# A two-attention transformer block with experts: gate logits as extra columns, raw rows scattered early, finished rows scattered home

## The diff under test

The gate is linear, so its logits can be carried through the residual stream: the product of the raw row and the gate matrix with its mean taken out, `G - mean(G)`, is kept as eight extra columns beside the 128 features (`LW` = 136). Every product that adds to the residual stream gets eight columns more (`wqkv`, `wout`, `w2s`, `wo`, and the biases), computed once on the chip. A row record also holds the norm's mean and reciprocal deviation, the score and the token's number (`PW` = 140).

The class `Route` replaces the first part of the expert layer. The first 32 tiles (24 in the second layer) are routed and scattered, raw, inside the rounds of the layer before; the other 32 (40) are routed inside the expert phase, beside its first blocks. The expert loop is unrolled; it loads record rows, normalises them on VectorE, and after the second product adds bias, score and residual in place. Each finished block is scattered by the token's number directly to its final row (to `out` in the second layer, to a DRAM buffer `xres` in the first, which plain transfers bring back into SBUF). The gather and the addition of fetched rows are gone. Sixteen rounds of retention and fourteen of attention are unrolled where there were ten and four.

```diff
+LW = D + E
+MEAN, RSTD, SCORE, TOKEN, PW = LW, LW + 1, LW + 2, LW + 3, LW + 4
-NBLK = 2 * HBLK
+NBLK = NT + 2 * (E - 1)
...
+        route0 = Route(nc, buf, moe, sem, 0, 32)
+        route1 = Route(nc, buf, moe, sem, 1, 24)
...
+class Route:
...
+    def root(self, pool, g):
+        nc, row, moe = self.nc, self.buf["row"], self.moe
+        tiles, n = slice(8 * g, 8 * g + 8), 6 * g
...
+        nc.gpsimd.tensor_tensor(row[:, tiles, RSTD], moe["g_var"][:], self.buf["mhalf"][:, 0:8], ALU.pow).then_inc(self.rooted, 1)
+    def scatter(self, pool, k, first, count):
+        if first == self.parts[k].start:
+            pool.wait_ge(self.placed, k + 1)
+        for i in range(first, first + count):
+            pool.indirect_dma_start(self.moe["xdisp"][self.layer],
+                                    bass.IndirectOffsetOnAxis(ap=self.moe["posi"][:, i:i + 1], axis=0),
+                                    self.buf["row"][:, i, :], None).then_inc(self.scattered[k], 16)
+    def logits(self, dve, k):
...
+        dve.wait_ge(self.rooted, 2 * (self.parts[k].stop // 8))
+        self.then(dve, nc.vector.tensor_tensor(t1, row[:, tiles, D:LW], row[:, tiles, RSTD:RSTD + 1].to_broadcast([P, n, E]),
+                                               ALU.mult))
...
 def expert_layer
+        @block.sync
+            sp.wait_ge(route.scattered[0], 16 * route.count[0])
+            for j in range(NBLK):
+                if j >= XB:
+                    sp.wait_ge(y_sb, j - XB + 1)
+                if j == FIRST:
+                    sp.wait_ge(route.scattered[1], 16 * route.count[1])
+                sp.dma_start(xb[:, j % XB, :], moe["xdisp"][route.layer][j * P:(j + 1) * P, :]).then_inc(xl[j % XB], 16)
...
+        @block.gpsimd
+            def finished(j):
+                pool.wait_ge(y_sb, j + 1)
+                pool.indirect_dma_start(back["rows"], bass.IndirectOffsetOnAxis(ap=oi[:, j:j + 1], axis=0),
+                                        yo[:, j, 0:width], None, bounds_check=NT * P - 1,
+                                        oob_is_err=False).then_inc(back["out"][j >= FIRST], 16)
+            route.scatter(pool, 1, route.parts[1].start, route.count[1])
+            for j in range(NBLK):
+                finished(j)
...
+        @block.tensor
+            pe.wait_ge(route.mapped, 1)
+            if const:
+                for i in range(E * HC):
+                    last = nc.tensor.matmul(bank[7][:, i * E:(i + 1) * E], moe["w2T"][:, i, :], moe["G"][:],
+                                            start=True, stop=True)
+                last.then_inc(mix_ps, 1)
...
+        @block.vector
+            def normalise(j):
...
+                dve.wait_ge(xl[j % XB], 16 * (j // XB + 1))
+                nc.vector.tensor_scalar(xn[:, j % 2, :], x[:, 0:D], x[:, MEAN:MEAN + 1], x[:, RSTD:RSTD + 1],
+                                        ALU.subtract, ALU.mult).then_inc(normed, 1)
+            def biased(j):
...
+                nc.vector.tensor_tensor(yb[:, j % 2, 0:width], bank[4 + j % 2][:, 0:width],
+                                        moe["b2bc"][:, ds(e * LW, width)], ALU.add).then_inc(y_raw, 1)
+            def finish(j):
+                nc.vector.tensor_copy(oi[:, j:j + 1], x[:, TOKEN:PW])
+                dve.wait_ge(y_raw, j + 1)
+                nc.vector.scalar_tensor_tensor(yo[:, j, 0:width], yb[:, j % 2, 0:width], x[:, SCORE:SCORE + 1],
+                                               x[:, 0:width], ALU.mult, ALU.add).then_inc(y_sb, 1)
+            def routing(j):
+                if j == 0:
+                    route.scores(dve, 1)
+                if j == 3:
+                    route.take_counts(dve, 1, TOTALS, RANKS)
+                if j == 4:
+                    route.running(dve, 1)
+                if j == 6:
+                    route.places(dve, 1)
+                if j == 8:
+                    route.block_map(dve, 1)
+            route.logits(dve, 1)
+            route.choose(dve, 1)
+            dve.wait_ge(route.mapped, 1)
+            normalise(0)
+            normalise(1)
+            copy_xT(0)
+            for j in range(NBLK):
+                if j + 1 < NBLK:
+                    copy_xT(j + 1)
+                if j + 2 < NBLK:
+                    normalise(j + 2)
+                if j >= 2:
+                    biased(j - 2)
+                    finish(j - 2)
+                routing(j)
...
 def linear_attention
+                if known(b) and ROUTE_AT + 3 <= b < ROUTE_AT + 3 + route.count[0] // 4:
...
+                    route.scatter(pool, 0, 4 * (b - ROUTE_AT - 3), 4)
...
 def retention
+                if known(b) and ROUTE_AT + 4 <= b < ROUTE_AT + 4 + route.count[0] // 2:
+                    route.scatter(pool, 0, 2 * (b - ROUTE_AT - 4), 2)
+                if known(b) and b in (20, 24, 28):
+                    route.root(pool, (b - 20) // 4 + 3)
-            def add_fetched(k):
-                dve.wait_ge(fetched[k], 128)
-                for i in range(8):
-                    add_rows(nc, buf, moe, HT + 8 * k + i)
...
+def load_rows(sp, buf, route, back, k):
+    sp.wait_ge(back["out"][k], 16 * (route.count[k] + E - 1))
+    rows = back["rows"].rearrange("(p t) c -> p t c", t=NT)
+    for i in range(route.parts[k].start, route.parts[k].stop, 8):
+        sp.dma_start(buf["lin"][:, i:i + 8, :], rows[:, i:i + 8, :]).then_inc(back["loaded"][k], 16)
```

More of the change, by code:

```diff
@@ L111, in build @@
+        route0 = Route(nc, buf, moe, sem, 0, 32)
+        route1 = Route(nc, buf, moe, sem, 1, 24)
+        back = dict(rows=xres, out=[sem("rows_out0"), sem("rows_out1")], loaded=[sem("rows_in0"), sem("rows_in1")])
+        final = dict(rows=out.rearrange("p t d -> (p t) d"), out=[sem("final_out0"), sem("final_out1")])
         setup(nc, ap, buf, moe, bulk, sem)
         with phase(nc, "attention") as psem:
-            linear_attention(nc, ap, buf, moe, bulk, psem)
+            linear_attention(nc, ap, buf, moe, bulk, route0, psem)
@@ L263, in load_bulk @@
         sp.dma_start(moe["w1b"][:, :, HID:W1W], ap["b1"]).then_inc(bulk["w"], 16)
+        sp.dma_start(moe["w2T"][:], ap["w2T"]).then_inc(bulk["w"], 16)
     if part == 2:
         sp.dma_start(moe["U128"][:], ap["before"]).then_inc(bulk["w"], 16)
[L266 to L271, removed]
@@ new lines, in load_bulk, with linear_attention @@
+        sp.dma_start(moe["tok"][:], ap["token"]).then_inc(bulk["w"], 16)
+    if part in (3, 4, 5, 6):
+        layer, half = divmod(part - 3, 2)
+        for i in (range(0, ZCHUNKS // 2), range(ZCHUNKS // 2, ZCHUNKS))[half]:
+            sp.dma_start(moe["xdisp"][layer][i * ZBLK * P:(i + 1) * ZBLK * P, :].rearrange("(p r) d -> p (r d)", p=P),
+                         moe["zrow"][:].rearrange("p r d -> p (r d)")).then_inc(bulk["zero"][layer], 16)
+BULK_W = 16 * 9
+def linear_attention(nc, ap, buf, moe, bulk, route, sem):
+    bank, ident, lin = buf["bank"], buf["ident"], buf["lin"]
@@ L321, in rounds @@
                 body(b, b)
-            with eng.Fori(0, (NB - 6) // 2) as i:
+            with eng.Fori(0, (ROUTE_AT - 2) // 2) as i:
                 body(2 * i + 2, 0)
                 body(2 * i + 3, 1)
-            for b in range(NB - 4, NB):
+            for b in range(ROUTE_AT, NB):
                 body(b, b % 2)
@@ L359, in _ @@
             stack(1, 1, 1)
-            for part in range(5):
+            for part in range(7):
                 load_bulk(sp, ap, buf, moe, bulk, part)
-                if part < 4:
+                if part < 6:
                     stack(part + 2, part % 2, part // 2 + 2)
-            with sp.Fori(3, NB // 2) as i:
+            with sp.Fori(4, NB // 2) as i:
                 stack(2 * i, 0, i + 1)
                 stack(2 * i + 1, 1, i + 1)
-            sp.wait_ge(bulk["w"], 80)
-            sp.wait_ge(bulk["zero"], 16 * ZCHUNKS)
+            sp.wait_ge(bulk["w"], BULK_W)
+            sp.wait_ge(bulk["zero"][1], 16 * ZCHUNKS)
         @block.gpsimd
@@ L409, in _ @@
                 lower_parts(b)
+            gate_columns(0, 0)
             rounds(pool, body)
+            route.root(pool, 7)
         @block.tensor
@@ L471, in kv_transposes @@
                     pe.wait_ge(an_done, 2 * b)
+                if known(b) and b == ROUTE_AT + 2:
+                    pe.wait_ge(route.read, 2)
                 for g in range(4):
@@ L530, in body @@
                         back_transposes(b - 1, 1)
+                    if s == 10 and known(b) and b == ROUTE_AT + 2:
+                        pe.wait_ge(an_done, 2 * b)
+                        route.counts(pe, 0, TOTALS, RANKS)
                     if s == 11 and before:
@@ L548, in _ @@
                 values(b)
+            pe.wait_ge(mix_in, 48)
+            for i, side in enumerate((wout_n[:], wo_n[:, 0:P], wo_n[:, P:2 * P])):
+                nc.tensor.matmul(RING[0][:, i * E:(i + 1) * E], side, moe["G"][:], start=True, stop=True)
+            pe.wait_ge(g_copied, 2)
```

(172 more changed lines are left out.)

657 lines of the change are left out of this document (284 added, 373 removed).

## What the kernel has to compute

```python
def experts(x):                                  # x: normalised tokens, (8192, 128)
    xr = x @ wg_red.T                            # 16 columns
    wg_unit = wg / maximum(norm(wg, axis=1), 1e-4)
    gates = softmax(xr @ wg_unit.T, axis=1)      # 8 experts
    idx, scores = argmax(gates, 1), max(gates, 1)
    out = zeros_like(x)
    for e in range(8):
        h = gelu(x @ w1[e] + b1[e])              # 512 hidden
        out = out + (idx == e)[:, None] * (h @ w2[e] + b2[e])
    return out * scores[:, None]

x = x + linear_attention(layernorm(x))           # 16 heads of 8, 128 random features, W_out, b_out
x = x + experts(layernorm(x))
x = x + retention(layernorm(x))                  # 8 heads, keys of 16, values of 32, wo
x = x + experts(layernorm(x))
```

## Baseline

| | us |
|---|---|
| median of 3 runs | 1556.33 |
| lowest, highest | 1555.79, 1560.89 |
| profiled execution, its own time | 1556.35 |
| span of the profiled execution | 1554.6 |

### Profiler output for the unedited kernel

One profiled execution on the slowest core, in us unless ns is written; L12 is line 12 of the kernel. 1 busy time (PEld: TensorE's weight loads), 2 busy tenths in 40 slices (PEclk: granted clock), 3 DMA queues, 4 the chain that ended last, 5 costly groups with the idle time before them and its releaser, 6 DMA issues. The chain is left out here.

```text
span 1554.6 us, 40987 instructions
## 1 busy us (share of the span) xinstructions
PE 1211.3 (78%) x11057; PEld 927.3 (60%) x11058; DVE 1032.4 (66%) x2632; ACT 916.1 (59%) x2142; POOL 793.3 (51%) x1102
## 2 busy tenths in 40 slices
PE   3878787788788776579995776899999865799940
PEld 2444444444444435569995555688888655699940
DVE  1999999999999994522224466899999546222232
ACT  2999999999999982245552333455555422455520
POOL 5443343344334303671340588799999536713435
PEclk8999999999999995589997678899999955799985
DMA  4974333433443311166672344233443201666742
GB/s 94 248 236 79 63 71 69 73 61 71 74 67 67 68 19 34 44 204 201 205 223 81 95 95 109 76 116 116 121 118 117 67 2 43 201 207 206 224 145 95
DMA packets 187211, 175.15 MB, mean 113 GB/s; under 512 B 26368, under 2 KB 153744, under 8 KB 187024
## 3 DMA queue, kind: packets, MB, share of 16 engines
q1 hardware_dynamic: 156352, 116.35, 31.2%
q10 hardware_dynamic: 22608, 41.29, 7.2%
q0 software_dynamic: 8192, 16.79, 3.8%
HBM read 79.94 MB, written 53.18 MB: 86 GB/s over the span
## 5 line engine op out<-in xcount | busy, mean ns | idle before, releaser
L608 ACT ACTIVATE a_ex<-a_neg 128x512 f32<-128x512 f32 x512 | 305.8, 630 | 0.0
L1113 ACT ACTIVATE f_hT<-bank,f_wc 128x128 f32<-128x128 f32 x624 | 178.4, 368 | 153.9 <-PE bank L1078 136.4
L761 POOL DMA_INDIRECT xn_all<-ydisp,posi x128 | 128.4, 1003 | 180.8 <-DMA ydisp<-f_yb 143.7
L1145 DVE TENSOR_TENSOR f_yb<-bank,b2bc 128x128 f32<-128x128 f32 x156 | 45.4, 291 | 237.3 <-PE bank L1088 227.3
L601 ACT ACTIVATE a_neg<-bank 128x512 f32<-128x512 f32 x288 | 172.7, 600 | 34.8 <-PE bank L448 28.7
L380 POOL TENSOR_TENSOR a_rest<-a_qk,a_parts 128x512 f32<-128x512 f32 x32 | 37.2, 1163 | 285.1 <-ACT a_parts L578 285.1
L1088 PE MATMUL bank<-w2s,f_hT 128*128 x1248 | 173.8, 282 | 1.9 <-issue 1.6
L681 DVE SCALAR_TENSOR_TENSOR a_kphi<-bank,a_ex 128x512 f32<-128x512 f32 x256 | 168.7, 680 | 7.7 <-ACT a_ex L608 7.5
L1078 PE MATMUL bank<-f_xT,f_wc 128*128 128x128 f32 x1248 | 171.6, 282 | 0.7
L681 DVE SCALAR_TENSOR_TENSOR a_qphi<-bank,a_ex 128x512 f32<-128x512 f32 x256 | 170.7, 678 | 0.3 <-ACT a_ex L608 0.3
L667 DVE TENSOR_SCALAR a_neg<-bank 128x512 f32<-128x512 f32 x224 | 152.5, 681 | 23.8 <-PE bank L448 20.3
(11 more groups left out here) (183 smaller groups left out, 2665.0 us busy)
## 6 DMA issues: line engine op xcount, KB each, us to landing
f_wc<-w1b ACTq DMA_DIRECT2D x156, 258.0 KB, 2.4
a_stk<-a_bounce SPq DMA_DIRECT2D x192, 128.0 KB, 4.5
r_stk<-r_bounce SPq DMA_DIRECT2D x384, 64.0 KB
a_bounce<-a_parts SPq DMA_DIRECT2D x32, 384.0 KB, 2.3
r_bounce<-r_parts SPq DMA_DIRECT2D x96, 128.0 KB, 1.7
f_xb<-xdisp SPq DMA_DIRECT2D x156, 64.0 KB
ydisp<-f_yb SPq DMA_DIRECT2D x156, 64.0 KB
xdisp<-zrow SPq DMA_DIRECT2D x13, 384.0 KB, 6.0
```

What stands on the lines that cost most here:

```text
L608: nc.scalar.activation(ex[:, s % 4, :], neg[:, s % 4, :], ACT.Exp, scale=-1.0 if s % 2 == 0 or s == 9 else 1.0).then_inc(expd, 1)
L761: pool.indirect_dma_start(buf["xn_all"][:, tile, :], None, rows, bass.IndirectOffsetOnAxis(ap=moe["posi"][:, tile:tile + 1], axis=0)).then ...
L1113: nc.scalar.activation(hT[:, p, k * P:(k + 1) * P], bank[2 + p % 2][:, k * P:(k + 1) * P], ACT.Gelu, bias=wc[:, p, HID + k:HID + k + 1]).t ...
```

## Timing with the edit

The edit saved 8.2% of the run time.

| | before | after |
|---|---|---|
| median, us | 1556.06 (4 runs) | 1431.03 (4 runs) |
| lowest, highest | 1554.65, 1560.89 | 1425.51, 1432.65 |
| span of the profiled execution | 1554.6 | 1423.7 |

The ratio is 0.9176, with a 95% interval of 0.9153 to 0.9199. The time is 125 us shorter, and it lies inside the forecast range, 26 us above the forecast. The profiled execution of the changed kernel is the shortest of the four, so the two profiles differ by 131 us.

A forecast was written before the change was run, and what follows sets the result against it. Attention was held by VectorE and ScalarE, expert blocks by TensorE, with heads and a tail beside them. 1556 - 134 (heads) - 48 (tail) - 8 (plain loads) + 15 (attention) + 10 (retention) + 13 (loops) = 1404, say 1405 us, range 1365 to 1455.

The forecast's parts named there:

- The heads: Both expert layers' heads: leave the path except parts estimated at 16 us each, 134 us less.
- The tail: End of the second expert layer: finished blocks scattered while later blocks run, 10 us left, 48 us less.
- The step that failed: Retention: roots, routing and 24 scatters on GpSimd, busy 321 of 412 us, add 10 us; plain loads save about 8.
- The other term of retention: Retention's start: loading finished rows by plain transfers saves about 8 us.
- Attention: Attention: routing, root and gate columns, where VectorE has no room, add 15 us, with setup.
- The loops: Expert loops: wider products and routing waits on VectorE add 5 us, the second's wait for late tokens 8 us.
- The rival of a chain on VectorE: Expert loops: five VectorE operations per block set 3.1 us, not 2.1; 156 us given back, about 1562 us; slower 0.03.

## Review

### Why the direction was right, and which terms were not

The main cause: work that stood alone in the two expert heads and at the end now runs beside the loops and beside attention. The two heads fell from 83.7 and 84.1 us to 22.7 and 14.1 us, together 131.0 us, and the tail from 57.8 to 9.8 us, 48.0 us. The other stages cost 48 us net, and 1554.6 us became 1423.7 us in the profiled executions.

The heads had been put at 134 us less, each keeping 16 us. That holds in the sum, as the two errors offset each other in part: the second kept 14.1 us and the first 22.7, because 64 small products of the second weight matrix and the gate take 13.79 us there at a granted clock of 0.50, which is the 1.2 GHz level, TensorE having waited 9.6 us just before them. With the first layer's early routing and scatter moved back into its head, the head took 62.3 us and the kernel 1458.33 us, so early placement is worth about 40 us of the 61; the remaining 21 us stay without it, and no run parts the carried logits from the rest of the change there. With the second layer's moved behind retention in the same way, its head took 68.1 us, 54.0 of its 70.0 us back.

The tail had been put at 48 us less, with 10 us left of it, by GpSimd's pace of 1.26 us per transfer: measured 48.0 and 9.8 us. With the second half of the blocks scattered only after the loop the tail was 58.4 us and the kernel 1480.43 us, so it is the overlap that removes it. That 10 us were left is luck: they had been allowed for scatters still to be issued, but the last one was issued 2.1 us after the last block, and 8.0 of the 9.8 us are GpSimd's drain at the phase's end, which begins beside the last scatters and which had no place in that sum.

The step that failed is retention, in two terms. GpSimd's busy 321 of 412 us was read as room, and the second layer's early part (norm roots on GpSimd, the routing, 24 scatters) was put at 10 us; it took 51 us by the rounds (244.5 to 296.0 us), and with all of it moved behind retention, retention fell by 46.6 us. The average hid that GpSimd is busy for 91% of the steady rounds, beside a TensorE at 100% and a VectorE at 95%. So two scatters, 2.5 us of GpSimd, made a round of 10.0 us one of 11.9 us, and three roots, 10.6 us, one of 19.8 us. GpSimd is not the whole of it: the round of 19.1 us is held by the routing on VectorE, busy there for 18.2 of 20 us with GpSimd at 9.5. As this part saved 54.0 us in the head, the kernel without it, at 1437.01 us, is not clearly slower than the changed kernel at 1431.03 us. The Trainium skill ("GPSIMD Engine Reference", section 4, "When to use GPSIMD") says that the transfers GpSimd issues have their descriptors made by a pair of its own cores; the trace agrees as far as it goes, with about 0.96 us of GpSimd for an indirect transfer and 0.30 us before the next.

The other term of retention is its mirror image. Loading finished rows by plain transfers was put at 8 us saved at retention's start. The gap before retention did lose these additions, 8.48 us of VectorE in the kernel before:

```profile
836.79 8.48 DVE L768 SCALAR_TENSOR_TENSOR xs<-xn_all,sc,xs 128x128 f32<-128x128 f32 x32
```

The gap became 2.1 us longer all the same, since GpSimd's drain of 10.35 us took their place; but the rounds that had fetched rows became 38 us shorter (136.2 to 97.9 us). With 32 gathers that nothing reads put back there, retention took 41.4 us more: again GpSimd's issue time, but for at most about 3.6 us in which the last of them landed. The two errors, 41 us too few added and 30 us too few saved, largely cancel, so that retention came out 13 us longer; that the total lies only 26 us above the forecast is in part luck.

Attention had been put at 15 us more and took 21.8. The two rounds that route cost 15.2 us, and with the first layer's early routing moved into its head both were back at 17.1 us. The start is 2 us later, and the two rounds in which more weights and cleared buffers are loaded are 5 us longer; no run took these loads away, so that part stays open. The 32 scatters cost attention nothing that shows: the rounds that hold them stay at 17.1 us, since GpSimd is busy there for only 30.4 of 40 us, scatters included.

The loops had been put at 13 us more, 8 of them for a wait in the second: 0.7 and 10.5 us. In the second, 6.84 us is one wait for the late tokens at the first block that needs them, and 3.5 us are three waits of TensorE for VectorE in the first blocks, where VectorE also routes; in the first loop, only 0.7 us longer than before, such waits came to 3.7 us. The rival of a chain on VectorE that sets 3.1 us per block did not come about: the first loop took 2.1 us per block, with VectorE busy 97 of 166 us.

### What to carry to other kernels

Before work is moved onto an engine that looks free, read its busy time in one steady round of the stage that will take it, not over the stage: here 78% over retention was 91% in the rounds, where 32 gathers cost 1.29 us each and two scatters made a round 1.9 us longer. The same early placement was worth 40 us for 15 us in attention, where GpSimd had room, and 54 us for 47 us in retention, where it had next to none. Work taken off such an engine is as much a gain as work put on it is a cost, so both belong in the sum.

### What the runs showed of the hardware

GpSimd's drain at the end of retention was longer the more indirect transfers the phase had issued, though they had been issued well before. These are the drains with 0, 24 and 56 transfers in the phase: with the early part moved behind retention, in the changed kernel, and with the 32 gathers put back (duration in ns three times, then the start). Each begins with the same last operation of GpSimd, a root's power of 1.65 us, so 0.1, 2.1 and 4.7 us of them lie behind it:

```profile
L1260 POOLq DRAIN  x1: 1768/1768/1768, 1204.1 to 1204.1; - x1
L1245 POOLq DRAIN  x1: 3735/3735/3735, 1229.2 to 1229.2; - x1
L1245 POOLq DRAIN  x1: 6350/6350/6350, 1275.2 to 1275.2; - x1
```

At the ends of the two expert layers of the changed kernel, with 110 and 118 transfers, the drains last 10.35 and 8.01 us. The last scatter was done being issued 1.3 and 1.6 us after the drain's start, so 9.0 and 6.4 us lie behind it; the number of transfers is not all that counts. In the last layer SyncE's wait for the landing of all of them was over at 1417.2 us, 5.3 us before the drain ended. What the drain waits for was not tested.

The time that an indirect scatter of rows to the expert blocks takes to land is not fixed. The trace gives it for the scatters in the heads of the kernel before (first), for those in attention and retention of the changed kernel, and for the 24 of retention when they were moved into the head (last); for those issued in the loops it gives none:

```profile
DMA to landing us min/median/max: 2.2/2.2/2.8
```

```profile
DMA to landing us min/median/max: 2.3/3.8/6.3
```

```profile
DMA to landing us min/median/max: 2.3/2.3/2.9
```

In the heads the DMA engines were busy for 0.20 of the time in the kernel before and for 0.23 in the run that moved the 24, in retention for 0.34 and in attention for 0.43; the median landing was 2.2, 2.3, 3.0 and 4.9 us. So the scatters land later where more other transfers run; no run changed those transfers alone. The Trainium skill ("DMA: Bandwidth & Descriptors", section "Anatomy of one DMA — SWDGE (gpsimd) path") gives a fixed part of about 2.0 us, most of it the receipt of the write. The scatters of the kernel before, at 2.2 us, agree with the size; no run here shows what it consists of.
